# A graph layer with linear attention and experts: an order changed in the stream of node groups, and a projection moved from the node stage to the mix

## Chip, cores and metric

One Trainium2 chip, one core. The metric is the device time of one execution in microseconds. A lower time is better.

## The reference, cut to what matters

There are 6250 nodes of 256 channels and 106250 edges, sorted by destination node. The weight names are those of the kernel.

```python
xn = layernorm(x)
# graph attention, 8 heads of 32 channels
q, k, v = xn @ Wq + bq, xn @ Wk + bk, xn @ Wv + bv
e       = edge_attr @ We
alpha   = sum over a head of q[dst] * (k[src] + e) / sqrt(32)
out     = segment softmax of alpha over dst, applied to (v[src] + e), summed by dst
gnn     = out + xn @ Ws + bs                  # the skip projection
# mix: linear attention over all nodes, then a feed-forward net of width 1024
mix     = norm2(z + ff(z)), z = norm1(xn + attention(xn) @ Wo + bo)
x       = x + gnn + mix
# experts: 8 experts, each node takes its two likeliest
x       = x + sum over the two of p_e * expert_e(layernorm(x))
```

## The kernel before, in words

Four programs run one after another, each ended by a barrier of all engines. Within each, the five engines have their own instruction lists, written out by hand, and wait for one another through semaphores. Every engine runs its list in order, so an instruction that waits holds all behind it. There is no planner.

**prepare (L181), the node stage.** It walks over 49 tiles of 128 nodes. GpSimd adds x and three biases (`add_x`, L315) and looks up a row of destinations (`look_up`, L308); VectorE makes mean and variance (`moments`), ScalarE the deviation, VectorE the normalised tile (`normalise`). TensorE transposes it (`columns`, L343), and multiplies the transposed tile by six weight matrices, two at a time, in three products of 512 columns (`products`, L351, called from `step`, L360): keys and values of the mix into bank MX, keys and values of the graph attention into KV, and query and skip projection into QS. VectorE empties the banks (`keys_values`, `queries`, `mix_keys`, `mix_values`, L433 to L453); L443 adds the skip half to x plus biases. `negative`, an exponential on ScalarE and `feature` make the feature map, and TensorE adds phi(k) times v to a running state (`add_state`, L335). VectorE also finds for each node where its edges end (`find_tile`, `name_tile`, `count_edges`, L464 to L487). VectorE's order within a tile is L489 to L503. SP stores four tensors per tile and loads the tile after next (`store`, L262).

**edges_and_mix (L558).** It walks over 104 groups of 8 tiles of 128 edges. GpSimd gathers for each edge tile the rows of keys and values (L705) and of queries (L707), 16 indirect DMAs per group, into buffers for two groups. TensorE projects the edges (`project`, L774), VectorE adds, multiplies and reduces to scores (`keys_and_values`, `product`, `score`, L1032 to L1055), and later writes messages; TensorE sums them by node (`sum_nodes`, L800). Beside it runs the mix of one node tile per two groups, cut into 14 slots `s` that each engine's `mix_slot` hands out: the even group takes s = 0 to 7, the odd group 8 to 15. All of the mix's products go through one PSUM bank, M. Slot 6 multiplies by Wo, and VectorE's `residual` (L954) adds it to xn and writes y; slots 7 and 8 normalise; slot 9 transposes z; slots 10 to 13 are the feed-forward net. In slot 6 of the next tile VectorE adds the row that prepare stored (x plus skip, `mx_xs`, L981), and ScalarE's queue stores the result and loads the next row (L862 to L864). TensorE runs slots 4 to 7 at the end of a group (L835 to L838); behind them stands the next group's projection of edges.

**merge (L1157)** joins nodes whose edges cross tiles.

**experts (L1328).** First comes the stream of node groups: 7 groups of 7 node tiles. VectorE weighs the two partial sums of each node (`compare`, `weigh_parts`), adds them up (`add_up`, L1752: two multiplies, two adds and statistics over 128 x 1792 elements), ScalarE normalises, TensorE transposes in four pairs (`columns_of`, L1550) and makes the gate logits (`gates`, L1561). VectorE chooses two experts (`choose`, L1782), TensorE counts the choices (`count`, L1572), and from the counts VectorE finds each node's place (`find_places`, L1806). GpSimd then sends the rows to their places, 14 indirect DMAs per group (L1529 to L1535). VectorE's order is L1823 to L1837, TensorE's is

```python
for m in range(MACROS + 1):
    for g in range(PAIRS):
        if m < MACROS:
            columns_of(m, g)
            if g:
                gates(m, g - 1)
    if m < MACROS:
        gates(m, PAIRS - 1)
    if m:
        count(m - 1)
```

When all sends have landed, 105 slots of 128 rows go through their experts, and the two results of each node are fetched and added.

## Time and profile before

| | us |
|---|---|
| median of 3 runs (lowest, highest) | 3260.11 (3256.52, 3264.68) |
| the profiled execution's own time | 3258.49 |
| its span, from first to last instruction | 3256.8 |

Busy in the span: TensorE's multiplies 80%, VectorE 76%, GpSimd 61%, ScalarE 40%. A matmul of fp32 appears as two records in the trace. Busy shares are means over stages with different limits; a stage has to be read by itself, and in it the wait that ends last. GpSimd counts as busy only while it works on an instruction, not in the pause of about 0.3 us that the trace shows between two indirect DMAs ("issue").

### The profile page before, as it was taken

Reading aid. Unit: us, or ns where it says so; the run is one execution under the profiler, and the core shown is the slowest. Engines: PE = TensorE matmul, PEld = TensorE weight load, DVE = VectorE, ACT = ScalarE, POOL = GpSimd, SP = SyncE. Lnnn points to the kernel's source line nnn. Section 1 sums busy time; section 2 is a strip of 40 time slices with the busy share of each in tenths; the row PEclk is TensorE's granted clock in tenths of the full one; section 3 lists DMA queues with packets and bytes.
Section 4 is the critical chain, followed back from the end, with each engine's and each line's share of the span. In section 5 each row is a group of like instructions: output and inputs, shape, how many; then the busy total and the mean of one; then the engine's idle time right before and its main releaser. Section 6 shows DMA issues by size and latency. Waiting matters only on the chain. (4 is left out here: it accounts for less than half of the span.)

```text
span 3256.8 us, 50920 instructions
## 1 busy us (share of the span) xinstructions
PE 2621.3 (80%) x12684; PEld 2048.2 (63%) x12685; DVE 2464.8 (76%) x5127; ACT 1306.9 (40%) x2946; POOL 1986.8 (61%) x2061
## 2 busy tenths in 40 slices
PE   6999588888888888888888888888883133799991
PEld 3444367777676767666676766676762133699991
DVE  5888588888888888888888888888884576244444
ACT  3555044444444444444444444444431132244440
POOL 1222577777777777777777777777774556333320
PEclk8999789999999999999999999999996555899996
DMA  6444688888888888888888888988884445222226
GB/s 206 135 134 136 229 251 272 282 271 266 272 278 275 276 272 273 273 273 271 273 267 282 274 272 264 281 269 270 274 278 141 157 172 176 73 72 71 71 72 244
DMA packets 374906, 724.66 MB, mean 223 GB/s; under 512 B 51877, under 2 KB 257361, under 8 KB 361300
## 3 DMA queue, kind: packets, MB, share of 16 engines
q1 hardware_dynamic: 233060, 339.26, 36.1%
q0 software_dynamic: 120496, 364.69, 33.3%
q10 hardware_dynamic: 21312, 20.29, 1.9%
q8 instruction: 14, 0.23, 0.0%
q14 instruction: 24, 0.20, 0.0%
HBM read 528.49 MB, written 197.72 MB: 223 GB/s over the span
## 5 line engine op out<-in xcount | busy, mean ns | idle before, releaser
L705 POOL DMA_INDIRECT arena<-kv_d,arena x832 | 802.2, 964 | 254.9 <-issue 244.8
L707 POOL DMA_INDIRECT arena<-q_d,arena x832 | 802.0, 964 | 253.7 <-issue 242.7
L784 PE MATMUL banks<-arena 128*128 128x256 f32 x3328 | 792.8, 391 | 52.4 <-DMA arena<-in_edge_cols 29.8
L784 PEld LDWEIGHTS banks<-arena 128*128 128x128 f32 x3328 | 649.5, 198 | 149.4 <-issue 24.0
L810 PE MATMUL banks<-arena 128*128 128x273 f32 x1664 | 514.3, 437 | 40.5 <-ACT arena L917 30.6
L917 ACT ACTIVATE arena<-banks 128x273 f32<-128x273 f32 x832 | 321.6, 398 | 260.3 <-PE banks L810 242.8
L810 PEld LDWEIGHTS banks<-arena 128*128 128x128 f32 x1664 | 299.0, 204 | 193.4 <-ACT arena L917 144.0
L1039 DVE TENSOR_TENSOR arena<-arena,banks 128x1024 f32<-128x1024 f32 x208 | 252.5, 1214 | 144.3 <-DMA arena<-q_d,arena 124.1
L1540 POOL DMA_INDIRECT y_d<-arena x105 | 117.1, 1115 | 288.3 <-DVE arena L1881 206.6
L356 PE MATMUL banks<-arena 128*128 128x512 f32 x588 | 268.1, 606 | 10.1 <-ACT arena L400 4.7
L1041 DVE TENSOR_TENSOR banks<-arena,banks 128x1024 f32<-128x1024 f32 x208 | 255.6, 1229 | 7.2
L1053 DVE TENSOR_REDUCE arena<-arena 128x32 f32<-128x1024 f32 x208 | 252.8, 1215 | 3.6
L1048 DVE TENSOR_TENSOR arena<-banks,arena 128x1024 f32<-128x1024 f32 x208 | 253.5, 1219 | 0.3
L1103 DVE TENSOR_TENSOR arena<-arena,banks 128x1024 f32<-128x1024 f32 x208 | 246.4, 1206 | 0.0
L867 ACT ACTIVATE arena<-banks 128x256 f32<-128x256 f32 x49 | 18.8, 385 | 550.7 <-PE banks L727 550.7
L1608 PEld LDWEIGHTS banks<-arena 128*128 128x128 f32 x1680 | 207.2, 194 | 7.3 <-issue 1.0
L1608 PE MATMUL banks<-arena 128*128 128x128 f32 x1680 | 208.1, 277 | 1.2 <-ACT arena L1685 0.6
L1617 PE MATMUL banks<-arena 128*128 x840 | 198.5, 379 | 0.0
L356 PEld LDWEIGHTS banks<-arena 128*128 128x128 f32 x588 | 109.0, 192 | 138.6 <-issue 137.6
L763 PEld LDWEIGHTS banks<-arena 128*128 128x128 f32 x1568 | 190.3, 191 | 6.6
L312 POOL DMA_INDIRECT arena<-in_dst,arena x49 | 50.8, 1036 | 230.6 <-DVE arena L473 215.7
L763 PE MATMUL banks<-arena 128*128 128x128 f32 x1568 | 190.8, 274 | 0.0
(287 smaller groups left out, 3951.9 us busy)
## 6 DMA issues: line engine op xcount, KB each, us to landing
part_d<-arena SPq DMA_DIRECT2D x104, 1092.0 KB, 8.4
arena<-in_edge_cols SPq DMA_DIRECT2D x104, 1024.0 KB
arena<-slot_d SPq DMA_DIRECT2D x105, 136.0 KB, 2.1
arena<-kv_d,arena POOLq DMA_INDIRECT x832
arena<-q_d,arena POOLq DMA_INDIRECT x832
kv_d<-arena SPq DMA_DIRECT2D x49, 256.0 KB, 2.0
arena<-y_d SPq DMA_DIRECT2D x7, 1792.0 KB, 10.3
arena<-in_L_ffn_W SPq DMA_DIRECT2D x16, 512.0 KB
```

What stands on the lines that cost most here:

```text
L356: mm = eng.matmul(bank[:].rearrange("p (w n) -> p w n", w=2), xnT[b][:, c], w6[:, 2 * n:2 * n + 2, c], start=c == 0, stop=c == KD - 1)
L705: eng.indirect_dma_start(kv[b][:, t], None, kv_d, bass.IndirectOffsetOnAxis(src_c[b][:, t:t + 1].bitcast(I32), 0)).then_inc(done, 16)
L707: eng.indirect_dma_start(q[b][:, t], None, q_d, bass.IndirectOffsetOnAxis(dst_c[b][:, t:t + 1].bitcast(I32), 0)).then_inc(done, 16)
L763: mm = eng.matmul(M[:, f * P:(f + 1) * P], w1[:, c, ff * P:(ff + 1) * P], x1T[:, c], start=c == 0, stop=c == KD - 1)
L784: mm = eng.matmul(E_ps[h][:, t * D:(t + 1) * D], ea[b][:, c, e:e + P], we[:, c], start=c == 0, stop=c == KD - 1)
L810: eng.matmul(U[t % 2][:, 0:ROW], same[b][:, t], msg[b][:, t], start=True, stop=True)\
L917: eng.activation(part[b][:, t], U[t % 2][:, 0:ROW], ACT.Copy).then_inc(u_sb, 1)
L1039: eng.tensor_tensor(ve[b][:, half(h)], kv[b][:, half(h), D:], e4, ALU.add).then_inc(ve_ready, 1)
L1041: eng.tensor_tensor(e4, kv[b][:, half(h), 0:D], e4, ALU.add).then_inc(kj_ready, 1)
L1048: eng.tensor_tensor(kj[h], E_ps[h].rearrange("p (t c) -> p t c", t=HT), q[b][:, half(h)], ALU.mult)\
L1053: eng.tensor_reduce(alpha[b][:, h * HT * H:(h + 1) * HT * H], kj[h].rearrange("p t (h c) -> p (t h) c", h=H), AX, ALU.add)\
L1608: mm = eng.matmul(HP[b % 2][:, j * P:(j + 1) * P], w1s[b % 2][:, c, j * P:(j + 1) * P], xT[b % 2][:, c], start=c == 0, stop=c == KD - 1)
```

## The change

It has two parts.

The skip projection leaves the node stage. `prepare` keeps five weight matrices; its third product has only the query, 256 columns. The add of the skip half (L443) is gone. SP stores x plus biases (`xb`) instead, right after the load of x, and GpSimd's next add waits for that store. VectorE's order in a tile is new: the minimum (`negative`) directly behind `mix_keys`, `normalise` ahead of `keys_values`, `name_tile` behind that, and `mix_values` behind `queries`. In the mix, slot 7 multiplies the transposed tile by Ws into bank M once y has been written, slot 8 on VectorE adds it to the stored row, and slot 9 on TensorE waits for that add. The weight Ws is a fifteenth load at the start of the stage.

In the stream of node groups TensorE's count of the last group's choices moves from the end of a group's turn to behind the gates of its first pair. VectorE's first multiply of `add_up` becomes `weigh_messages` and stands ahead of `find_places`.

Left out below are changes of names and signatures, the list of weights, and the declaration of buffers (`w6` to `w5`, `qs` to `q`, a new `ws`) and semaphores.

```diff
@@ -250,8 +251,8 @@
             eng.dma_start(xt[1], x[P:2 * P, :]).then_inc(x_in[1], 16)
-            for w in (4, 5, 0, 1, 2, 3):
-                eng.dma_start(w6[:, w], weights[w].rearrange("(k p) n -> p k n", p=P)).then_inc(loaded, 16)
+            for w in (3, 4, 0, 1, 2):
+                eng.dma_start(w5[:, w], weights[w].rearrange("(k p) n -> p k n", p=P)).then_inc(loaded, 16)
             for w in range(7):
...
@@ -265,11 +266,12 @@
                     eng.dma_start(xt[b], x[bass.ds((i + 2) * P, P), :]).then_inc(x_in[b], 16)
+                eng.wait_ge(xb_ready, i + 1)
+                eng.dma_start(xb_d[bass.ds(i * P, P), :], xb[b]).then_inc(xb_out[b], 16)
                 eng.wait_ge(kv_sb, i + 1)
                 eng.dma_start(kv_d[bass.ds(i * P, P), :], kv[b]).then_inc(stored[b], 16)
-                eng.wait_ge(xs_sb, i + 1)
-                eng.dma_start(q_d[bass.ds(i * P, P), :], qs[b][:, 0:D]).then_inc(stored[b], 16)
-                eng.dma_start(xs_d[bass.ds(i * P, P), :], qs[b][:, D:]).then_inc(stored[b], 16)
+                eng.wait_ge(q_sb, i + 1)
+                eng.dma_start(q_d[bass.ds(i * P, P), :], q[b]).then_inc(stored[b], 16)
 
...
@@ -315,7 +318,7 @@
                 if not isinstance(i, int) or i >= 2:
-                    hold(eng, xs_sb, i - 1, passed)
+                    eng.wait_ge(xb_out[b], 16 * u)
                 eng.tensor_tensor(xb[b], xt[b], b6[:, 3], ALU.add).then_inc(xb_ready, 1)
...
@@ -348,19 +351,19 @@
 
-            def products(i, b, n, bank, done, out_of, count):
+            def products(i, b, first, wide, bank, done, out_of, count, ring):
                 eng.wait_ge(xnT_sb, i + 1)
-                if not isinstance(i, int) or i >= (2 if n == 0 else 1):
+                if not isinstance(i, int) or i >= ring:
                     eng.wait_ge(out_of, count)
                 for c in range(KD):
-                    mm = eng.matmul(bank[:].rearrange("p (w n) -> p w n", w=2), xnT[b][:, c],
-                                    w6[:, 2 * n:2 * n + 2, c], start=c == 0, stop=c == KD - 1)
+                    mm = eng.matmul(bank.rearrange("p (w n) -> p w n", w=wide), xnT[b][:, c],
+                                    w5[:, first:first + wide, c], start=c == 0, stop=c == KD - 1)
                 mm.then_inc(done, 1)
 
             def step(i, b, u, state=True):
-                products(i, b, 2, MX, mix_ps, mk_sb, 2 * i)
-                products(i, b, 0, KV[b], kv_ps, kv_sb, i - 1)
-                products(i, b, 1, QS, qs_ps, xs_sb, i)
+                products(i, b, 3, 2, MX[:], mix_ps, mk_sb, 2 * i, 1)
+                products(i, b, 0, 2, KV[b][:], kv_ps, kv_sb, i - 1, 2)
+                products(i, b, 2, 1, Q[:, 0:D], q_ps, q_sb, i, 1)
                 if not isinstance(i, int) or i < NT - 1:
...
@@ -427,20 +430,18 @@
                 if not isinstance(i, int) or i >= 2:
-                    eng.wait_ge(stored[b], 64 * u)
+                    eng.wait_ge(stored[b], 48 * u)
                 eng.tensor_scalar(xn[b], xt[b], mom[b][:, 0:1], rstd, ALU.subtract, ALU.mult).then_inc(xn_ready, 1)
 
             def keys_values(i, b, u):
                 eng.wait_ge(kv_ps, i + 1)
                 if not isinstance(i, int) or i >= 2:
-                    eng.wait_ge(stored[b], 64 * u)
+                    eng.wait_ge(stored[b], 48 * u)
                 eng.tensor_tensor(kv[b], KV[b][:], b6[:, 0:2].rearrange("p w n -> p (w n)"), ALU.add).then_inc(kv_sb, 1)
 
             def queries(i, b):
-                eng.wait_ge(qs_ps, i + 1)
-                eng.wait_ge(xb_ready, i + 1)
-                eng.tensor_tensor(qs[b][:, 0:D], QS[:, 0:D], b6[:, 2], ALU.add)
-                eng.tensor_tensor(qs[b][:, D:], QS[:, D:], xb[b], ALU.add).then_inc(xs_sb, 1)
+                eng.wait_ge(q_ps, i + 1)
+                eng.tensor_tensor(q[b], Q[:, 0:D], b6[:, 2], ALU.add).then_inc(q_sb, 1)
 
...
@@ -491,16 +492,16 @@
                 mix_keys(i, b)
-                mix_values(i, b)
                 negative(i, b)
-                keys_values(i, b, u)
                 if not isinstance(i, int) or i < NT - 1:
                     normalise(i + 1, 1 - b, u + b)
+                keys_values(i, b, u)
+                name_tile(i, b)
                 queries(i, b)
+                mix_values(i, b)
                 feature(i, b, u)
                 if not isinstance(i, int) or i >= 1:
                     count_edges(i - 1, 1 - b, u - 1 + b)
-                name_tile(i, b)
 
...
@@ -671,8 +672,8 @@
                     eng.dma_start(mx_xn, xn_d[0:P, :]).then_inc(mx_in, 16)
-                    eng.dma_start(mx_xs, xs_d[0:P, :]).then_inc(mx_xs_in, 16)
-                    for to, of in ((wq, mats[0]), (wo, mats[1]), (w1, mats[2]), (w2, mats[3])):
+                    eng.dma_start(mx_xb, xb_d[0:P, :]).then_inc(mx_xb_in, 16)
+                    for to, of in zip((wq, wo, w1, w2, ws), mats):
                         eng.dma_start(to, of.rearrange("(k p) n -> p k n", p=P)).then_inc(loaded, 16)
...
@@ -685,7 +686,7 @@
 
-        LOADS = 14 * 16
+        LOADS = 15 * 16
 
...
@@ -748,8 +749,14 @@
                     mm.then_inc(wo_ps, 1)
+                elif s == 7:
+                    eng.wait_ge(y_sb[0], k + 1)
+                    for c in range(KD):
+                        mm = eng.matmul(M[:, 0:D], xnT[:, c], ws[:, c], start=c == 0, stop=c == KD - 1)
+                    mm.then_inc(skip_ps, 1)
                 elif s == 9:
                     eng.wait_ge(z_sb[0], k + 1)
+                    eng.wait_ge(skip_sb, k + 1)
                     for c in range(KD):
...
@@ -861,7 +868,7 @@
                     if is_tile(k):
-                        eng.dma_start(mx_xs, xs_d[bass.ds(k * P, P), :]).then_inc(mx_xs_in, 16)
+                        eng.dma_start(mx_xb, xb_d[bass.ds(k * P, P), :]).then_inc(mx_xb_in, 16)
                 if s == 0 and is_tile(k):
...
@@ -977,8 +984,8 @@
                     eng.wait_ge(scaled2, k)
-                    eng.wait_ge(mx_xs_in, 16 * k)
-                    eng.tensor_tensor(mx_out, mx_out, mx_xs, ALU.add).then_inc(summed, 1)
+                    eng.wait_ge(skip_sb, k)
+                    eng.tensor_tensor(mx_out, mx_out, mx_xb, ALU.add).then_inc(summed, 1)
                 if not is_tile(k):
...
@@ -1013,6 +1020,10 @@
                     scale_and_offset(k, 0)
+                elif s == 8:
+                    eng.wait_ge(skip_ps, k + 1)
+                    eng.wait_ge(mx_xb_in, 16 * (k + 1))
+                    eng.tensor_tensor(mx_xb, M[:, 0:D], mx_xb, ALU.add).then_inc(skip_sb, 1)
                 elif s == 9:
...
@@ -1581,10 +1592,10 @@
                             gates(m, g - 1)
+                    if m and g == 1:
+                        count(m - 1)
                 if m < MACROS:
                     gates(m, PAIRS - 1)
-                if m:
-                    count(m - 1)
             eng.wait_ge(routed, 1)
...
@@ -1749,9 +1760,12 @@
 
+            def weigh_messages(m):
+                row = rows[:, tiles_of(m), :]
+                eng.tensor_tensor(messages(row), messages(row), per_head(w[:, :, 0:H], MACRO), ALU.mult)
+
             def add_up(m):
                 row, more_rows = rows[:, tiles_of(m), :], ext[m % 2]
-                eng.tensor_tensor(messages(row), messages(row), per_head(w[:, :, 0:H], MACRO), ALU.mult)
                 link(eng.tensor_tensor(messages(more_rows), messages(more_rows), per_head(w[:, :, H:], MACRO), ALU.mult))
...
@@ -1823,6 +1837,7 @@
                     weigh_parts(m)
+                    weigh_messages(m)
                 if m >= 2:
                     find_places(m - 2)
                 if m < MACROS:

```

## Rows read from the trace of the kernel before

**Rows 1.** Stretches: bounds, length, busy us (instructions) per engine, clock, DMA share, GB/s
```profile
46.00:339.00 293.00, 286.38 (x835) 136.44 (x834) 259.90 (x879) 168.67 (x231) 80.71 (x92) 0.99 0.40 134
355.00:2467.00 2112.00, 1824.87 (x8694) 1449.97 (x8694) 1809.97 (x3237) 897.01 (x2043) 1604.21 (x1664) 0.95 0.88 272
2573.00:2787.00 214.00, 69.78 (x322) 65.89 (x322) 141.89 (x419) 62.92 (x112) 131.78 (x117) 0.50 0.52 176
```

**Rows 2.** Timeline of VectorE, two tiles: start, us, line, operation [idle before, releaser]
```profile
251.10 0.43 DVE L421 BATCH_NORM_STATS2 arena<-arena 128x6 f32<-128x256 f32 x1 [0.18 <-issue]
...
255.55 0.41 DVE L443 TENSOR_TENSOR arena<-banks,arena 128x256 f32<-128x256 f32 x1
255.88 0.41 DVE L462 SCALAR_TENSOR_TENSOR arena<-arena 128x256 f32<-128x256 f32 x1
...
259.43 0.50 DVE L457 TENSOR_SCALAR arena<-arena 128x256 f32<-128x256 f32 x1
...
261.65 0.42 DVE L442 TENSOR_TENSOR arena<-banks,arena 128x256 f32<-128x256 f32 x1 [0.41 <-PE banks L356]
...
263.72 0.43 DVE L421 BATCH_NORM_STATS2 arena<-arena 128x6 f32<-128x256 f32 x1 [0.19 <-issue]
```

**Rows 3.** Timeline of TensorE, the products of two tiles
```profile
256.20 5.41 PE L356 MATMUL banks<-arena 128*128 128x512 f32 x12 [0.18 <-ACT arena L400]
...
262.38 5.41 PE L356 MATMUL banks<-arena 128*128 128x512 f32 x12
```

**Rows 4.** Line L705, half the gathers: duration ns min/median/max, first and last start
```profile
L705 POOL DMA_INDIRECT arena<-kv_d,arena x832: 953/957/1328, 355.2 to 2464.3; - x167
```

**Rows 5.** VectorE's waits, 440 to 2410 us: total us, times, longest
```profile
DVE arena L1039 <- DMA arena<-q_d,arena: 81.7, 48, 4.6
...
DVE arena L1039 <- PE banks L784: 20.0, 9, 2.8
```

**Rows 6.** Timeline of TensorE in the edge stage, two pairs of groups
```profile
875.51 2.08 PE L749 MATMUL banks<-arena 128*128 128x256 f32 x4 [0.47 <-ACT arena L882]
...
1403.36 1.13 PE L749 MATMUL banks<-arena 128*128 128x256 f32 x4 [0.47 <-ACT arena L882]
1404.33 3.62 PE L784 MATMUL banks<-arena 128*128 128x256 f32 x16
...
1410.03 0.38 PE L754 MATMUL banks<-ident,arena 128*128 128x128 f32 x2
```

**Rows 7.** Timeline of VectorE in the edge stage, the same second pair
```profile
1404.53 0.42 DVE L958 TENSOR_TENSOR arena<-banks,arena 128x256 f32<-128x256 f32 x1 [0.80 <-PE banks L749]
...
1412.25 0.42 DVE L1019 TENSOR_TENSOR arena<-arena 128x256 f32<-128x256 f32 x1
...
1421.06 0.21 DVE L1097 COPY arena<-banks 128x64 f32<-128x64 f32 x1
...
1427.75 1.22 DVE L1039 TENSOR_TENSOR arena<-arena,banks 128x1024 f32<-128x1024 f32 x1 [2.44 <-DMA arena<-q_d,arena]
```

**Rows 8.** Timeline of VectorE in the stream of node groups
```profile
2636.66 0.28 DVE L1749 TENSOR_TENSOR arena<-arena 128x112 f32<-128x112 f32 x1
2643.07 0.22 DVE L1810 COPY arena<-banks 128x56 f32<-128x56 f32 x1 [6.13 <-PE banks L1575]
...
2644.71 2.02 DVE L1754 TENSOR_TENSOR arena<-arena 128x1792 f32<-128x1792 f32 x1
...
2669.38 0.22 DVE L1810 COPY arena<-banks 128x56 f32<-128x56 f32 x1 [6.07 <-PE banks L1575]
```

**Rows 9.** Timeline of TensorE there: gates of a first pair
```profile
2661.22 1.79 PE L1568 MATMUL banks<-arena 128*128 128x8 f32 x8
```

**Rows 10.** Timeline of GpSimd there: first send, one beside a multiply, last send
```profile
2619.41 1.95 POOL L1533 DMA_INDIRECT slot_d<-arena  x1 [22.48 <-DVE arena L1818]
...
2649.82 1.76 POOL L1533 DMA_INDIRECT slot_d<-arena  x1 [0.30 <-issue]
...
2785.30 0.97 POOL L1533 DMA_INDIRECT slot_d<-arena  x1 [0.30 <-issue]
```

More of the change, by code:

```diff
@@ L140, in build @@
         xn_d = dram("xn_d", [NP, D])
-        xs_d = dram("xs_d", [NP, D])
+        xb_d = dram("xb_d", [NP, D])
         x1_d = dram("x1_d", [NP, D])
@@ L165, in build @@
                 Carve(arena, ARENA), x, dst, (src_cols, dst_cols, prev_cols),
[L166 removed]
+                (L0_gnn_Wk, L0_gnn_Wv, L0_gnn_Wq, L0_mix_Wk, L0_mix_Wv),
                 (L0_gnn_bk, L0_gnn_bv, L0_gnn_bq, L0_gnn_bs, L0_mix_bk, L0_mix_bv, L0_mix_ln2_b),
[L168 removed]
+                kv_d, q_d, xn_d, xb_d, extra_d)
         stage(edges_and_mix, ident, eps, src_t, dst_t, (rank_f, first_f, name_f), state, Carve(arena, ARENA), wide,
                       dst, edge_cols, L0_gnn_We,
[L171 removed]
+                      (L0_mix_Wq, L0_mix_Wo, L0_mix_W1, L0_mix_W2, L0_gnn_Ws), (L0_mix_bq, L0_mix_b1),
                       (L0_mix_bo, L0_mix_ln1_g, L0_mix_ln1_b, L0_mix_b2, L0_mix_ln2_g),
[L173 removed]
+                      kv_d, q_d, xn_d, xb_d, x1_d, part_d)
         work = ARENA - NT * ROW
@@ L181, in prepare @@
 def prepare(nc, sem, psum, ident, eps, src_t, dst_t, tables, state, node_f, last_i, carve, x, dst, cols, weights, biases,
-            kv_d, q_d, xn_d, xs_d, extra_d):
-    w6 = carve(6, KD, D)
+            kv_d, q_d, xn_d, xb_d, extra_d):
+    w5 = carve(5, KD, D)
     b6 = carve(7, D)
@@ L191, in prepare @@
     kv = [carve(2 * D) for _ in range(2)]
-    qs = [carve(2 * D) for _ in range(2)]
+    q = [carve(D) for _ in range(2)]
     mk = [carve(D) for _ in range(2)]
@@ L220, in prepare @@
         "pa_stats", "pa_mom", "pa_std", "pa_rstd", "xn_ready"))
-    xnT_ps, xnT_sb, kv_ps, qs_ps, mix_ps, acc_done = (sem(n) for n in (
-        "xnT_ps", "xnT_sb", "kv_ps", "qs_ps", "mixkv_ps", "state_added"))
-    kv_sb, xb_ready, xs_sb, mk_sb, neg_sb, exp_sb, phi_sb = (sem(n) for n in (
-        "kv_sb", "xb_ready", "xs_sb", "mixk_sb", "neg_sb", "exp_sb", "phi_sb"))
+    xnT_ps, xnT_sb, kv_ps, q_ps, mix_ps, acc_done = (sem(n) for n in (
+        "xnT_ps", "xnT_sb", "kv_ps", "q_ps", "mixkv_ps", "state_added"))
+    kv_sb, xb_ready, q_sb, mk_sb, neg_sb, exp_sb, phi_sb = (sem(n) for n in (
+        "kv_sb", "xb_ready", "q_sb", "mixk_sb", "neg_sb", "exp_sb", "phi_sb"))
     stored = [sem(f"pa_stored{b}") for b in range(2)]
+    xb_out = [sem(f"xb_out{b}") for b in range(2)]
     bias_made = sem("bias_made")
@@ L232, in prepare @@
     nodes_in = [sem(f"nodes_in{b}") for b in range(2)]
-    T, KV, QS, MX, A0, A1 = (psum[0], psum[6]), (psum[1], psum[7]), psum[2], psum[3], psum[4], psum[5]
+    T, KV, Q, MX, A0, A1 = (psum[0], psum[6]), (psum[1], psum[7]), psum[2], psum[3], psum[4], psum[5]
     HALF = TILES // 2
@@ L280, in _ @@
             for b in range(2):
-                eng.wait_ge(stored[b], 64 * ((NT + 1 - b) // 2))
+                eng.wait_ge(stored[b], 48 * ((NT + 1 - b) // 2))
+                eng.wait_ge(xb_out[b], 16 * ((NT + 1 - b) // 2))
             eng.wait_ge(extra_out, 16)
@@ L376, in _ @@
             mm.then_inc(ends_ps, 1)
-            eng.wait_ge(loaded, 6 * 16)
+            eng.wait_ge(loaded, 5 * 16)
             eng.wait_ge(ends_sb, 1)
@@ L558, in edges_and_mix @@
 def edges_and_mix(nc, sem, psum, ident, eps, src_t, dst_t, tables, state, carve, wide, dst, edge_cols, We, mats,
-                  columns, rows, kv_d, q_d, xn_d, xs_d, x1_d, part_d):
+                  columns, rows, kv_d, q_d, xn_d, xb_d, x1_d, part_d):
     we = carve(KD, D)
@@ L614, in edges_and_mix @@
         "y_sb", "y_stats", "y_mom", "y_std", "y_rstd", "y_off", "z_sb"))
-    scaled2 = sem("mx_scaled2")
+    scaled2, skip_ps, skip_sb = sem("mx_scaled2"), sem("mx_skip_ps"), sem("mx_skip_sb")
     def seen(v, n=1):
```

10 lines of the change are left out of this document (3 added, 7 removed).

## The prediction

> **What bounds the kernel now.** I read the busy times by stretch first, because the chain of waits follows only the last third and the four programs of the kernel run one after another: what a stage loses or gains adds to the end. [rows 1] give three stretches that the change touches. In the stream of nodes TensorE is busy 286 of 293 us and VectorE 260, so two engines are near their limit. In the edge stage TensorE and VectorE both stand at some 86%, and GpSimd, which looks less loaded, has all its 1664 gathers to issue. In the stream of node groups nobody is full: VectorE 142 of 214 us, TensorE 70, at half clock. So the timelines have to say which wait ends last in each.
>
> Node stream. Two tiles take 263.72 - 251.10 = 12.62 us on VectorE, which stands still only at the queries of every second tile, 0.41 us for TensorE [rows 2]. TensorE turns round in 6.18 us where VectorE is not late [rows 3], against 6.31 on average. The two are coupled, with TensorE slightly ahead as the bound.
>
> Edge stage. Gathers run from 355.2 to 2464.3 at about 0.96 us each [rows 4]; 1664 in 2110 us is one per 1.27 us, so GpSimd is issuing all the time and sets the pace: 32 gathers, 40.6 us per pair of groups. VectorE waits for them at its first add, 81.7 + 20.0 = 101.7 us over 48 pairs (the second line names TensorE, but its product ended long before; it is the same gather) [rows 5]. That is a slack of 2.1 us per pair and the number that the moved skip projection must not use up.
>
> Group stream. VectorE ends its weights at 2636.9 and then stands 6.13 us until TensorE has counted, which it does behind all transposes and gates of the next group; from count to count 26.31 us [rows 8]. GpSimd's sends start at 2619.41 and end at 2785.30 + 0.97 [rows 10]; the experts wait for the last one.
>
> **Node stream, part by part.** Gone on VectorE is the add of the skip half, a slot of 255.88 - 255.55 = 0.33 us per tile [rows 2]. The minimum now stands straight behind the add that it reads and waits for its end, 0.42 us for an add of that shape instead of a slot of 0.33: +0.1. VectorE's own work in a pair is 12.62 less the 0.41 shown and about 0.2 of smaller hesitations, an estimate from the same rows: 12.0; less 0.66, plus 0.2, gives 11.5. The minimum at 259.43 took 0.50 us while GpSimd added x; the lookup and add now start earlier in the tile, which may give back 0.2. I take 11.4, or 5.7 per tile.
>
> TensorE loses half of its third product. Twelve passes of 512 columns run in 5.41 us [rows 3]; a pass of 256 columns takes 3.62 / 16 = 0.23 [rows 6] instead of 5.41 / 12 = 0.45, so four of them save 0.9. Its turn is then 5.3, below VectorE's 5.7, and VectorE paces. The values for the mix now leave PSUM last, behind the queries; TensorE's next mix product waits for that, but transposing and copying take it about as long anyway. The saving is 1.2 us for each of 23 pairs, 28 us, plus about 2 us for one weight load fewer ahead of the stream and a shorter last tile: **-30 us**. Bounds: the slot alone, 0.33 x 46 = -15; TensorE's pace, (6.31 - 5.3) x 46 = -46. I stay near VectorE's sum because its rows are complete. SP still issues five transfers per tile (x plus bias in place of skip), the new one earlier, right behind the load of x; GpSimd's add now waits for that store, issued more than a tile earlier. Cover: one whole tile of buffering; if gone, the load of the tile after next is late.
>
> **Edge stage.** Per tile, thus per pair of groups, come four passes of 256 columns on TensorE (0.9 us) and one PSUM add on VectorE (0.33 to 0.42). One more weight load is issued once at the start, behind the first edges on SP's queue; the row load on ACT's queue keeps its place with other contents. What matters is two waits in TensorE's order. First, the skip product stands behind the residual: TensorE, done with the output projection, is held until VectorE's add at 1404.53 has ended at 1404.95, then multiplies; the projection of edges that started at 1404.33 [rows 6, 7] starts some 1.6 us later, and all sums behind it. Second, the transposes of z at 1410.03 wait for the skip add, which sits where the gain multiply starts, 1412.25 [rows 6, 7]: 2.7 us late. Down the odd group nothing in TensorE's queue gives this back, so the weights that VectorE copies at 1421.06 are due about 2.7 us later; VectorE itself arrives 0.33 later and waits about 1.5. In all 1.8 us, against 2.44 idle before the first add at 1427.75 [rows 7] and 2.1 on average. So I take **0**, narrowly. Ends: below nothing is excluded because GpSimd paces; above, where TensorE runs at half speed (four such passes took 2.08 instead of 1.13 [rows 6]) the hold is 2.6 us, 0.5 too much in 48 pairs, +24 us.
>
> **Group stream.** The count moves behind the first pair's gates. In the group at hand these end at 2661.22 + 1.79 [rows 9], and the two counting products of 56 columns have 2.3 us from there. VectorE is through its weights at 2636.94, one period of 26.31 later at 2663.3; the 2.02 us multiply that now precedes finding places [rows 8] carries it to 2665.3. The whole 6.13 goes and VectorE's period is 20.2. The count also waits for the choices, which VectorE makes ahead of its weights, so earlier; the transposes behind it start one count later, and the reader of their gates stands behind three more multiplies and adds on VectorE.
>
> Now GpSimd is late next: 14 sends at 0.97 + 0.30 are 17.8 us, and a send beside one of VectorE's big operations takes 1.76 [rows 10], +0.79, four times a group: 21.0. It starts 6.13 - 2.02 = 4.1 earlier, 2615.3, and has 98 sends: 124.5 us, plus 19 big operations (three left in the first period, four in each of four more) x 0.79 = 15. End 2754.5 to 2756.5, the larger with stray collisions, against 2786.3: **-30 us**. The Trainium skill, page SBUF — State Buffer, section Who interferes with whom, infers that an elementwise operation on two tensors takes only the shared read interface and leaves descriptor generation alone. The row disagrees, and the row decides; by the page GpSimd would need 17.8, VectorE would pace, and the gain would be some 36.
>
> **Sum.** 3258.49 (the profiled execution, of which 3256.8 is span) - 30 + 0 - 30 = 3198.5; the median shown lies 1.6 above that execution, so 3200.
>
> **Rivals.** (1) The edge stage turns from GpSimd to the VectorE-TensorE loop: 2.3 to 3 us per pair instead of 1.8. For it: the slack is only 2.1, and gathers jitter. Against: the last four groups carry no mix and absorb several us, and TensorE's slow spells follow its idle stretches, which shrink. +10 to +40: 3210 to 3240; chance 0.17, of which 0.03 lies beyond +70.
>
> (2) In the node stream VectorE and TensorE take turns: the keys wait for their product, the product for the late values. Tile 6.0 instead of 5.7, gain 14 + 2: 3214; 0.10. Against: by the order above the product has 0.2 to 0.3 us to spare, little.
>
> (3) Slower: TensorE's clock falls in the node stream, because it now waits in every tile. At the lower level the products take 9.0 us instead of 5.41 - 0.9 = 4.5, a tile about 10: (10 - 6.3) x 46 = +170 instead of -30, 3400. It decides once some 14 of 48 tiles run at 1.2 GHz. For it: rows 6 show a slow spell in a stage with waits. Against: that stage still has a granted clock of 0.95 [rows 1]. Chance 0.03. The Trainium skill, page TensorE: Matmul & The Clock Gate, section A second HAM failure mode: psum-queue depth-cycling, tells of a kernel whose short idle stretches between groups of matmuls made the clock swing.
>
> (4) The count doesn't do what it says: it ends later than VectorE asks, and half the wait stays. Period 23: gain 13, so 3217; 0.06.
>
> **How the numbers follow.** My case has 0.64: node stream -18 to -40, groups -25 to -36, edges up to +10, hence 3184 to 3218; the predicted time is its middle. The range runs up to 3236 to take in (2), (4) and most of (1). A measurement here can tell about 0.3%, 10 us, from no change. Slower takes (3) and the tail of (1), 0.06; same 0.02, the part of (1) that just cancels the gains; faster 0.92.
>
> **What would show it.** Node stream: pair of tiles near 11.4 us, no idle at the queries, TensorE waiting for the values' copy. Edge stage: first to last gather still near 2110 us, VectorE's gather wait near zero, a new wait at the weights' copy. Groups: no wait before finding places, GpSimd's sends without gaps, last one about 30 us nearer to the first. It is wrong if the gathers stretch beyond 2120 us, or if a tile stays above 6 us.

## The result, and the profile after

The kernel after takes 3211.86 us (median of 4 runs, 3208.49 to 3214.01) against 3262.39 (3256.52 to 3265.71) before, a ratio of 0.9845 with a 95% interval of 0.9832 to 0.9857: 50 us less. A gain was forecast, with 3200 as the likeliest time and 3184 to 3236 as the range.

The profiled executions differ by 44.9 us of span, 3256.8 against 3211.9 (the one before lies 3.9 us below its median, the one after 1.8 above). The starts of GpSimd's indirect DMAs cut that into stages:

| us | before | after | difference | forecast |
|---|---|---|---|---|
| start to first gather (node stage) | 355.2 | 331.0 | -24.2 | -30 |
| first to last gather (edge stage) | 2110.3 | 2114.8 | +4.5 | 0 |
| last gather to first send | 153.9 | 152.7 | -1.2 | -4.1 |
| first to last send (group stream) | 165.9 | 141.8 | -24.1 | -26 to -28 |
| last send to end | 471.5 | 471.6 | +0.1 | 0 |

The busy times of the three stretches after, same columns as [rows 1] (the engines stand in the order TensorE, its weight loads, VectorE, ScalarE, GpSimd; the rows call them PE, PEld, DVE, ACT, POOL):

```profile
46.00:316.00 270.00, 250.17 (x835) 134.82 (x834) 254.10 (x837) 168.60 (x231) 82.84 (x93) 0.99 0.45 146
...
331.00:2447.00 2116.00, 1873.46 (x8895) 1468.82 (x8895) 1828.71 (x3288) 898.05 (x2046) 1608.88 (x1664) 0.95 0.88 272
2552.00:2742.00 190.00, 69.29 (x322) 65.88 (x322) 141.70 (x419) 62.93 (x112) 136.58 (x129) 0.50 0.61 205
```

In the node stage VectorE is now the fuller engine, 254 of 270 us, and TensorE has 20 us to spare; the granted clock stayed at 0.99, so nothing came of the rival of a falling clock. In the group stream GpSimd's busy share rose from 62% to 72%, with the same 98 sends in a shorter stretch.

**Node stage.** VectorE's timeline, two tiles ("answers [rows 2]" means: the same place in the kernel after):

```profile
199.90 0.42 DVE L424 BATCH_NORM_STATS2 arena<-arena 128x6 f32<-128x256 f32 x1
...
202.12 0.29 DVE L458 TENSOR_SCALAR arena<-arena 128x256 f32<-128x256 f32 x1
...
205.08 0.71 DVE L486 SCALAR_TENSOR_TENSOR arena<-arena,node_f 128x127 f32<-128x127 int32 x1
...
211.52 0.42 DVE L424 BATCH_NORM_STATS2 arena<-arena 128x6 f32<-128x256 f32 x1
```

Two tiles take 211.52 - 199.90 = 11.62 us, against 12.62 before; that is 5.81 per tile. No wait for TensorE is left among them. But the last operation on destinations, L486, takes 0.71 us; in the kernel before the same operation (there L485) took 0.344 to 0.352 in all 49 tiles. What runs beside it is GpSimd's lookup, with the add of x close behind. TensorE (answers [rows 3]) and GpSimd at that place:

```profile
204.42 4.56 PE L359 MATMUL banks<-arena 128*128 128x512 f32 x12 [0.44 <-DVE arena L453]
...
210.20 4.56 PE L359 MATMUL banks<-arena 128*128 128x512 f32 x12 [0.43 <-DVE arena L453]
```

```profile
204.57 1.02 POOL L315 DMA_INDIRECT arena<-in_dst,arena  x1 [4.02 <-DVE arena L474]
205.62 0.75 POOL L322 TENSOR_TENSOR arena<-arena 128x256 f32<-128x256 f32 x1
```

TensorE waits 0.43 us in every tile for the mix values to leave their bank. The lookup lies at 204.57 to 205.59 because the tile is now named in the middle of VectorE's turn and not at its end.

**Edge stage.** The gathers of keys and values (answers [rows 4]), VectorE's waits over 416 to 2390 us (answers [rows 5]), and one pair of groups on TensorE and on VectorE (answers [rows 6, 7]):

```profile
L706 POOL DMA_INDIRECT arena<-kv_d,arena x832: 953/960/1355, 331.0 to 2444.6; - x167
```

```profile
DVE arena L1108 <- PE banks L805: 98.0, 49, 3.4
...
DVE arena L1050 <- issue: 20.4, 43, 0.5
...
DVE arena L1050 <- DMA arena<-q_d,arena: 1.4, 3, 0.5
```

```profile
1389.72 2.08 PE L755 MATMUL banks<-arena 128*128 128x256 f32 x4 [0.52 <-DVE arena L965]
...
1398.77 0.38 PE L761 MATMUL banks<-ident,arena 128*128 128x128 f32 x2
```

```profile
1408.86 0.23 DVE L1108 COPY arena<-banks 128x64 f32<-128x64 f32 x1 [2.66 <-PE banks L805]
...
1413.60 1.22 DVE L1050 TENSOR_TENSOR arena<-arena,banks 128x1024 f32<-128x1024 f32 x1 [0.48 <-issue]
```

VectorE's wait for gathers went from 81.7 us to 1.4, and a wait of 2.0 us per pair for the weights took its place. GpSimd still issues gather on gather: from the first start to the last end it stands for 507.1 us before and 506.9 after, always in pauses of some 0.30 us. The 4.5 us by which the stage grew are longer gathers, 1608.9 us busy after against 1604.2 before [rows 1]. The median on this line, 960 ns against 957 [rows 4], is no mark of the change: a second execution of the kernel after has 957.

**Group stream.** VectorE, TensorE and GpSimd (answers [rows 8 to 10]):

```profile
2595.99 0.21 DVE L1824 COPY arena<-banks 128x56 f32<-128x56 f32 x1
...
2616.15 0.21 DVE L1824 COPY arena<-banks 128x56 f32<-128x56 f32 x1
...
2617.79 2.02 DVE L1769 TENSOR_TENSOR arena<-arena 128x1792 f32<-128x1792 f32 x1
```

```profile
2591.99 1.79 PE L1579 MATMUL banks<-arena 128*128 128x8 f32 x8
2593.63 0.65 PE L1585 MATMUL banks<-arena 128*128 128x56 f32 x2
2594.08 0.63 PE L1586 MATMUL banks<-arena 128*128 128x56 f32 x2
```

```profile
2598.58 1.95 POOL L1544 DMA_INDIRECT slot_d<-arena  x1 [18.39 <-DVE arena L1832]
...
2604.91 0.97 POOL L1544 DMA_INDIRECT slot_d<-arena  x1 [0.30 <-issue]
...
2617.38 0.97 POOL L1544 DMA_INDIRECT slot_d<-arena  x1 [0.30 <-issue]
2618.66 1.99 POOL L1544 DMA_INDIRECT slot_d<-arena  x1 [0.31 <-issue]
...
2740.35 0.97 POOL L1544 DMA_INDIRECT slot_d<-arena  x1 [0.30 <-issue]
```

VectorE no longer waits before it finds places; from one to the next it is 20.16 us instead of 26.31. From the first send to the last GpSimd has no pause but its 0.30. The count ends at 2594.08 + 0.63 = 2594.71.

### The profile page after: what moved, and what is told of

Its sections match the earlier page's. It is cut to its first block and busy times, and to the rows that moved or that the text cites. A ratio compares the mean times of both kernels' runs of the same rounds, so it can differ in the third digit from the quotient of the medians.

```text
span 3211.9 us, 51357 instructions
## 1 busy us (share of the span) xinstructions
PE 2629.6 (82%) x12880; PEld 2064.9 (64%) x12881; DVE 2474.5 (77%) x5127; ACT 1306.5 (41%) x2946; POOL 1991.7 (62%) x2061
## 5 line engine op out<-in xcount | busy, mean ns | idle before, releaser
L791 PE MATMUL banks<-arena 128*128 128x256 f32 x3328 | 801.8, 394 | 42.7 <-DMA arena<-in_edge_cols 30.1
L817 PE MATMUL banks<-arena 128*128 128x273 f32 x1664 | 485.1, 414 | 50.1 <-ACT arena L924 34.4
L359 PE MATMUL banks<-arena 128*128 128x512 f32 (+1 forms) x588 | 226.7, 535 | 23.7 <-DVE arena L453 20.5
L777 PE MATMUL banks<-arena 128*128 128x256 f32 x784 | 182.9, 385 | 0.0
```

The source lines that it names most:

```text
L359: mm = eng.matmul(bank.rearrange("p (w n) -> p w n", w=wide), xnT[b][:, c], w5[:, first:first + wide, c], start=c == 0, stop=c == KD - 1)
L791: mm = eng.matmul(E_ps[h][:, t * D:(t + 1) * D], ea[b][:, c, e:e + P], we[:, c], start=c == 0, stop=c == KD - 1)
L817: eng.matmul(U[t % 2][:, 0:ROW], same[b][:, t], msg[b][:, t], start=True, stop=True)\
```

## The experiments

Each kernel was profiled once and timed beside the kernel before on the same chip. The table gathers all of them. Its times in us are read from the profiled executions; a ratio is the kernel's time over that of the kernel before, with its 95% interval. "Last messages" is the end of VectorE's last large operation of the edge stage.

| kernel | ratio [95%] | first gather | gathers, first to last | first gather to VectorE's last messages | sends, first to last |
|---|---|---|---|---|---|
| before | 1 | 355.2 | 2110.3 | 2129.9 | 165.9 |
| after | 0.9845 [0.9832, 0.9857] | 331.0 | 2114.8 | 2137.2 | 141.8 |
| stream_alone | 0.9908 [0.9891, 0.9924] | 356.9 | 2106.7 | 2129.5 | 141.5 |
| skip_alone | 0.9931 [0.9914, 0.9947] | 331.9 | 2117.8 | 2137.7 | 165.7 |
| count_alone | 0.9832 [0.9816, 0.9848] | 330.2 | 2115.3 | 2134.3 | 140.8 |
| count_alone_2 | 0.9841 [0.9827, 0.9854] | 331.7 | 2114.8 | 2138.3 | 140.8 |
| multiply_alone | 0.9897 [0.9880, 0.9913] | 330.5 | 2109.6 | 2133.1 | 156.2 |
| after_again | 0.9846 [0.9830, 0.9863] | 329.7 | 2110.1 | 2130.1 | 141.7 |
| skip_twice | 0.9860 [0.9843, 0.9876] | 329.5 | 2116.8 | 2140.3 | 141.8 |
| no_skip | 0.9833 [0.9817, 0.9850] | 328.1 | 2108.8 | 2131.4 | 141.7 |
| name_last | 0.9847 [0.9831, 0.9863] | 331.4 | 2113.2 | 2133.1 | 141.8 |
| apart | 0.9805 [0.9792, 0.9818] | 320.5 | 2116.0 | 2135.7 | 141.9 |
| apart_count | 0.9795 [0.9782, 0.9809] | 318.2 | 2114.3 | 2133.3 | 141.1 |

### The two halves by themselves

stream_alone is the kernel before with the new order in the stream of node groups and nothing else of the change:

```diff
+                    if m and g == 1:
+                        count(m - 1)
                 if m < MACROS:
                     gates(m, PAIRS - 1)
-                if m:
-                    count(m - 1)
...
                     weigh_parts(m)
+                    weigh_messages(m)
```

skip_alone is the kernel before with all the rest of the change and without these lines.

> The kernel before with the order in the stream of node groups alone (count behind the first pair's gates, first multiply ahead of finding places); node stage and mix as before. Theory: the three stages only add up, so this takes the stream's whole share, 28 us of 3261: median 3233, sends from first to last 142 us instead of 166, first gather still near 355, gathers from first to last near 2109, and the last gather lands 3.6 us after its start as before. Rival: part of what the stream gained in the profile came from what the skip projection's move left behind (another phase of the engines); then sends from first to last stay above 150 and the median above 3240.

Measured: 3229.42 us, ratio 0.9908, that is some 30 us less than the kernel before (the medians, 3229.42 and 3261.43, differ by 32); sends 141.5. The theory holds, and so does its size. One detail does not: VectorE could use the last gather only 7.05 us after its start, not 3.6, though the edge stage is that of the kernel before.

> The kernel before with the skip projection's move and the new order of the node stage alone; the stream of node groups as before. Theory: -24 in the node stage, +7.5 in and behind the edge stage (gathers 2109 to 2113.6 first to last, last landing 3.0 later), stream 166 us: median 3244. Rival: the 7.5 are what two executions differ by anyway; then gathers last 2109 to 2111, the last one lands 3.6 us after its start, and the median is 3237.

Measured: 3238.81 us, ratio 0.9931, 23 us less; first gather at 331.9. The verdict is mixed: gathers took 2117.8, as in the theory and beyond, while the last one landed 3.6 us after its start, as in the rival, and the total lies nearer to the rival's 3237 than to 3244. The 2117.8 do not speak for the theory, though. In this execution GpSimd paused six times for 0.9 to 1.8 us instead of 0.30, 6.5 us more in all, and the profile names nothing that it waited for; the kernel after has no such pause. One of the six:

```profile
2066.17 0.95 POOL L708 DMA_INDIRECT arena<-q_d,arena  x1 [1.78 <-issue]
```

The late last landing is no mark of the change either, since stream_alone has it and skip_alone not. The two halves together, 0.9908 - (1 - 0.9931) = 0.9839, make up the whole change's 0.9845 within its interval: neither takes from the other.

### Which of the two edits in the group stream does the work

count_alone is the kernel after with

```diff
                 if m < MACROS:
                     weigh_parts(m)
-                    weigh_messages(m)
                 if m >= 2:
                     find_places(m - 2)
                 if m < MACROS:
+                    weigh_messages(m)
                     add_up(m)
```

and multiply_alone the kernel after with

```diff
                         if g:
                             gates(m, g - 1)
-                    if m and g == 1:
-                        count(m - 1)
                 if m < MACROS:
                     gates(m, PAIRS - 1)
+                if m:
+                    count(m - 1)
```

> The kernel after with finding places ahead of the first multiply again; only the count is early. Theory: the count ends 0.7 us after VectorE asks for it, so VectorE waits 0.7 instead of 6.1 per group, sends start about 1.3 earlier than in the kernel after, and GpSimd paces all the same: within 3 us of the kernel after (3209 to 3215), sends 142 us first to last. Rival: the early multiply does a part of the work; then VectorE waits 2 us or more per group, sends last 148 or more, and the time is some 6 to 10 us above the kernel after.

> The kernel after with the count at the end of a group's turn again; only the multiply is early. Theory: VectorE still waits 6.1 - 2.0 = 4.1 us per group, its period is 24.3 and it paces: sends 155 us first to last, first send 4 us later than in the kernel after, some 16 us above the kernel after (about 3228). Rival: GpSimd's collisions with VectorE's large operations were what mattered, and the multiply moved out of their way does most of it: sends 148 or less.

Measured: 3205.92 us (0.9832) and 3227.51 us (0.9897). VectorE's timeline at the counts, first of count_alone, then of multiply_alone:

```profile
2589.64 0.22 DVE L1824 COPY arena<-banks 128x56 f32<-128x56 f32 x1 [0.80 <-PE banks L1586]
...
2610.55 0.22 DVE L1824 COPY arena<-banks 128x56 f32<-128x56 f32 x1 [0.78 <-PE banks L1586]
```

```profile
2595.09 0.22 DVE L1824 COPY arena<-banks 128x56 f32<-128x56 f32 x1 [4.00 <-PE banks L1586]
...
2619.33 0.22 DVE L1824 COPY arena<-banks 128x56 f32<-128x56 f32 x1 [3.98 <-PE banks L1586]
```

With the early count alone VectorE waits 0.8 us per group (0.7 was read off the kernel after), and that costs nothing, since GpSimd paces: sends 140.8 against 141.8. Its time lies 3 us below the 3209 to 3215 expected. With the early multiply alone 4.0 us stay (4.1 expected), VectorE's period is 24.24, and sends last 156.2. So the count does the work. The early multiply fills a wait of 0.8 us with 2.02 us of work, thus delays each group's places by 1.2, and nothing is gained by it. The traces say that it costs a little: from VectorE's last messages to the last send it is 268.5 to 269.3 us in the three profiled executions with the early count alone (two of them from the last set of runs) and 269.7 to 272.5, on average 2.5 more, in the seven with both edits. Whether that shows in the total was asked again in the last runs.

### What the skip projection cost the edge stage

skip_twice is the kernel after with

```diff
-                    for c in range(KD):
+                    for c in list(range(KD)) * 2:
                         mm = eng.matmul(M[:, 0:D], xnT[:, c], ws[:, c], start=c == 0, stop=c == KD - 1)
```

in slot 7. no_skip has neither that product nor the add of slot 8 (its output thus lacks the skip projection):

```diff
-                elif s == 7:
-                    eng.wait_ge(y_sb[0], k + 1)
...
-                    mm.then_inc(skip_ps, 1)
...
-                    eng.wait_ge(skip_sb, k + 1)
...
-                    eng.wait_ge(skip_sb, k)
+                    eng.wait_ge(mx_xb_in, 16 * k)
...
-                elif s == 8:
...
-                    eng.tensor_tensor(mx_xb, M[:, 0:D], mx_xb, ALU.add).then_inc(skip_sb, 1)
```

after_again is the kernel after, unchanged, beside them.

> The kernel after once more, beside the three that follow, to see what one execution differs from another. Both theories: median 3209 to 3214, first gather near 331, gathers 2110 to 2118 first to last.

> The kernel after with the skip product of slot 7 done twice over into the same bank (four more passes of 256 columns per node tile; the result is the same). Theory: the skip projection has used up the slack of the edge stage, so 1.1 us more per pair of groups lengthens it: VectorE's wait for its weights 3.1 instead of 2.0, gathers 2140 to 2165 first to last, +25 to +50. Rival: GpSimd still has slack to give, and what the stage lost is something else (gathers that collide with VectorE's operations, or what executions differ by): gathers below 2122, the time within 6 us of the kernel after.

> The kernel after with the skip product (slot 7) and its add (slot 8) left out and no wait for them: the output lacks the skip projection. Theory: the 3 to 8 us by which the edge stage is longer in the kernels with the moved projection come from those two; then from the first gather to VectorE's last messages it is 2129 to 2131 as in the kernel before, VectorE waits some 2 us per pair at its first add again, and the time is 4 to 8 below the kernel after. Rival: they are what executions differ by; then 2133 to 2138 here too and no gain.

Measured: 3206.59, 3213.15 and 3203.24 us. First, two executions of the same kernel after had 2114.8 and 2110.1 us from first to last gather, so a single difference of 4 us says little. Second, the doubled product cost 6.6 us, not 25 to 50, and the intervals of the two ratios overlap: the theory that the slack is used up falls, and the rival's bounds hold (gathers 2116.8, below 2122; the total just outside its 6). Of the 6.7 us by which these gathers took longer, some 4 are three pauses of GpSimd like those of skip_alone. TensorE's waits for the skip add and VectorE's for its weights, over 440 to 2390 us, show where the extra went; after_again, then skip_twice:

```profile
PE banks L761 <- DVE arena L1026: 31.2, 31, 1.3
...
DVE arena L1108 <- PE banks L805: 87.3, 48, 3.0
```

```profile
PE banks L761 <- DVE arena L1026: 3.0, 8, 0.9
...
DVE arena L1108 <- PE banks L805: 109.2, 48, 3.2
```

Some 54 us of passes were added (48 times 1.13 us at the shorter duration of [rows 6]); 28 of them went into TensorE's wait for the skip add, which was there anyway, and 22 made VectorE's wait for its weights longer (87.3 to 109.2), of which 15 came off its wait for gathers (17.6 to 2.8). Without the skip, VectorE waits for gathers again, in the same stretch:

```profile
DVE arena L1040 <- DMA arena<-q_d,arena: 81.3, 52, 3.3
```

Third, no_skip settles little: its stage from first gather to last messages, 2131.4, is as the theory had it, but after_again beside it has 2130.1, and its time lies 3.3 us below that of after_again, with overlapping intervals, where 4 to 8 were expected. So all kernels have to be taken together. That stage is 2129.5 to 2131.4 in the three without the moved projection and 2130.1 to 2138.3, on average 2134.8, in the nine that do it once: about 4.5 us more. Counted in GpSimd's timeline, gathers of over 0.99 us are 72 to 78 in the three and 77 to 92 in the nine, and what they take beyond 0.957 us is 9.7 to 11.6 against 12.3 to 14.2: some 3 us of the 4.5, and the two ranges do not touch. The rest is of the size by which executions of one kernel differ: the mean of all other gathers is 958.4 ns in the kernel after and 956.1 in after_again, which alone makes 3.6 us. That the long gathers meet VectorE's operations more often is a reading of these counts; which operation of the mix does it was not tried.

### The slow operation on destinations

name_last is the kernel after with the tile named at the end of VectorE's turn, as in the kernel before:

```diff
                 keys_values(i, b, u)
-                name_tile(i, b)
                 queries(i, b)
...
                     count_edges(i - 1, 1 - b, u - 1 + b)
+                name_tile(i, b)
```

> The kernel after with the naming of the tile again last in VectorE's turn, so that GpSimd's lookup of destinations runs beside the statistics of the next tile instead of beside VectorE's last operation on destinations (0.71 us there, 0.35 in the kernel before). Theory: the two collide, and apart the operation takes 0.35 again: tile 5.80 - 0.36 = 5.44, TensorE's own turn being 5.3; -17 us in the node stage, or -7 if the wait for TensorE takes back half; median 3194 to 3204, first gather 314 to 324. Rival: the 0.71 is not the lookup's doing (another wait, or the add of x that follows it); then the tile stays at 5.8 and the time within 3 us of the kernel after.

Measured: 3208.58 us, ratio 0.9847, first gather at 331.4: no gain, though the operation is short again. The row of L486 in name_last, then two minima from its VectorE timeline:

```profile
L486 DVE SCALAR_TENSOR_TENSOR arena<-arena,node_f x49: 340/345/348, 45.6 to 326.2; 128x127 f32<-128x127 int32 x49
```

```profile
201.87 0.40 DVE L458 TENSOR_SCALAR arena<-arena 128x256 f32<-128x256 f32 x1
...
207.41 0.69 DVE L458 TENSOR_SCALAR arena<-arena 128x256 f32<-128x256 f32 x1
...
211.31 0.43 DVE L424 BATCH_NORM_STATS2 arena<-arena 128x6 f32<-128x256 f32 x1 [0.19 <-issue]
```

GpSimd does it, as the theory had it, but not by the lookup alone. In the kernel after, L486 takes 0.71 us or more in exactly the 46 tiles in which GpSimd's add of x follows close behind the lookup. In the last two tiles with a lookup no add follows, and L486, 0.5 and 0.7 us into it (0.51 in the steady tiles), keeps its 0.34; it is so in all eight profiled executions with this order. One of the two in the kernel after, GpSimd and VectorE:

```profile
314.85 1.02 POOL L315 DMA_INDIRECT arena<-in_dst,arena  x1 [3.98 <-DVE arena L474]
```

```profile
315.36 0.34 DVE L486 SCALAR_TENSOR_TENSOR arena<-arena,node_f 128x127 f32<-128x127 int32 x1
```

So the add has a part in it, though by the trace it begins only at 205.62, 0.54 us after L486; name_last moved both, and no run moves one alone. And behind a later lookup GpSimd's add of x (201.37 to 202.11 and 207.22 to 207.95 in this profile) now lies beside the minimum, which takes 0.40 and 0.69 us in place of 0.29, and there is a pause of 0.19 at the loop's end. The pair of tiles stays at 11.67 (199.64 to 211.31). One collision had been exchanged for another; the kernel before had that one too, 0.50 at the second minimum of [rows 2].

So both were moved. apart is the kernel after with

```diff
                 mix_keys(i, b)
+                name_tile(i, b)
                 negative(i, b)
...
                 keys_values(i, b, u)
-                name_tile(i, b)
                 queries(i, b)
```

on VectorE, and in GpSimd's `add_x` one more wait:

```diff
+                eng.wait_ge(stats, i + 1)
                 eng.tensor_tensor(xb[b], xt[b], b6[:, 3], ALU.add).then_inc(xb_ready, 1)
```

apart_count has the order of count_alone besides.

> The kernel after with GpSimd's two operations of the node stage put beside VectorE operations that they did not slow so far: the tile is named between the mix keys' add and the minimum, so that the lookup runs beside the adds out of PSUM, and the add of x waits for the first statistics of its tile, so that it runs beside the comparison of 832 ends. Theory: what the tile lost was the collision each time (0.36 us at the last operation on destinations; when that was avoided, 0.1 and 0.4 at the minimum of every tile), so both gone leave 5.40 to 5.45 us per tile instead of 5.80: median 15 to 18 us below the kernel after. Rival: VectorE's own work was only hiding a turn of VectorE and TensorE (values out of the bank, products, queries) of about 5.8; then both operations take their short time and the tile stays above 5.7, the time within 4 us of the kernel after.

> As the one before, and in the stream of node groups finding places stands ahead of the first multiply again. Theory: the gains add up, 1 to 3 us below the one before, thus 16 to 21 below the kernel after. Rival: nothing from the second part beyond what executions differ by.

> The kernel after with finding places ahead of the first multiply, a second time, beside the others. Theory: 1 to 3 us below the kernel after, since the sends start 1.3 earlier and nothing is lost: a ratio to the kernel before of 0.983 to 0.985.

Measured: 3202.26 us (0.9805), 3197.63 us (0.9795) and 3213.19 us (0.9841), beside a kernel before of 3264.5. Rows of apart: the last operation on destinations, the minimum, two tiles on VectorE, a product of TensorE:

```profile
L487 DVE SCALAR_TENSOR_TENSOR arena<-arena,node_f x49: 345/346/349, 49.5 to 314.9; 128x127 f32<-128x127 int32 x49
```

```profile
L459 DVE TENSOR_SCALAR arena<-arena x49: 293/294/296, 23.1 to 306.4; 128x256 f32<-128x256 f32 x49
```

```profile
199.96 0.42 DVE L425 BATCH_NORM_STATS2 arena<-arena 128x6 f32<-128x256 f32 x1
...
211.01 0.42 DVE L425 BATCH_NORM_STATS2 arena<-arena 128x6 f32<-128x256 f32 x1
```

```profile
204.45 4.56 PE L360 MATMUL banks<-arena 128*128 128x512 f32 x12 [0.18 <-DVE arena L454]
```

Both operations take their short time in all 49 tiles, two tiles take 11.05 us, 5.53 each, and the first gather starts 10.5 us earlier than in the kernel after. The ratio is 0.0040 below that of the kernel after, 13 us; 15 to 18 were expected, since 5.40 to 5.45 per tile were. The collisions are the cause of that loss: the interval of apart, 0.9792 to 0.9818, lies wholly below both of the kernel after. Of the last 0.1 us of the tile, 0.07 is a pause of 0.15 us at the loop's end in every second tile, which the kernel after does not show; the rest was not followed up. apart_count lies another 0.0010 lower, inside the intervals. Its interval, 0.9782 to 0.9809, lies wholly below both of the kernel after (0.9832 to 0.9857 and 0.9830 to 0.9863), so it beats both kernels. count_alone, over its two sets, is 0.0004 and 0.0013 below the kernel after: not slower, and the few us that the traces show are likely but not settled in the total.

## Why the prediction was right, point by point

**The bounds.** Read stage by stage, they were the right ones: VectorE paces the node stage, GpSimd the edge stage and the group stream. The time lies inside the range of the main case, 3184 to 3218. The gain was 50 us where 60 were forecast. In the profiled executions it was 44.9; three terms share 12 of the 15 us that are missing there. The other 3 are the end of the edge stage, from the last gather to VectorE's last messages, 22.4 us instead of 19.6. That is no mark of the change: this stretch took 19.0 to 23.5 us in the profiled kernels, 22.8 and 22.5 in two without the moved projection.

**Node stage: -24.2 instead of -30.** The wait at the queries went, VectorE paces and TensorE waits for the values, as forecast. The tile is 5.81, not 5.7. The step that was mis-sized is the sum of VectorE's turn. It took every kept operation at its old duration, and of the collisions with GpSimd it saw the one that would go (the 0.50 at the minimum [rows 2]) but not that naming the tile earlier puts the lookup and the add behind it beside L486: 0.37 us more in a tile, 17 us in 46. That most of it did not show was luck: the rest of the turn came out shorter than summed (11.62 - 0.74 = 10.88 per pair against 11.4). The working took 0.41 us of waiting and 0.2 of hesitations off a pair; from start to start, over 15 pairs before and 17 after, the operation ahead of the queries (`normalise`) lost 0.71 and `name_tile`, which stood at the loop's end, 0.28. apart, with the collision gone, gained 13 us. Rival (2), turns of VectorE and TensorE, did not come true: VectorE has no wait for TensorE in the steady tiles.

**Edge stage: +4.5 instead of 0.** The signs came as named: gathers below 2120, VectorE's gather wait near zero, a new wait at the weights. The working was too tight, though: 1.8 us of 2.1 used up. Another 1.1 us cost at most 0.14 per pair (skip_twice), because half of it went into TensorE's new wait for the skip add. What was left out is that the pacing engine's own instructions can get longer: its gathers took 4.7 us more in all than in the kernel before, and 4.7 more on average over the kernels above (1607.5 with the moved projection, 1602.8 without). Some 3 us of that are clear of what executions differ by, as said above; that the skip product or its add causes them is likely, not shown. "GpSimd paces, so 0" holds for waits, not for the length of GpSimd's own instructions.

**Group stream: -28.1 instead of -30.** The wait of 6.13 us is gone, VectorE's period is 20.16 (20.2 forecast). Against VectorE's last messages of the edge stage, the first send came 4.0 us earlier (130.3 after them instead of 134.3; 4.1 forecast). GpSimd then needed 141.8 + 0.97 = 142.7 us, where 124.5 + 15 = 139.5 to 141 were summed: 22 sends were long, the 19 foreseen and three more, and 20 of them took 1.70 to 1.99 us where 1.76 was put in. The prediction gave the two edits one price; count_alone shows that the count is worth all of it. On the disputed rule the trace decides as before: the Trainium skill, page SBUF — State Buffer, section Who interferes with whom, infers that an operation on two tensors leaves descriptor generation alone. In the kernel after, the 19 sends that begin beside VectorE's multiplies and adds of 128 x 1792 take 1.72 to 1.99 us and sends beside its statistics 0.97. By the prediction's sum this no longer decides much: without those collisions GpSimd would need 17.8 us per group, and VectorE, at 20.16, would pace instead.

**The rivals.** No wait in the edge stage turned into +10 us (rival 1), the clock of the node stage stayed at 0.99 (rival 3), and the count came early enough (rival 4). The whole change does what it says.

## What to carry to other kernels

When an instruction is moved in one engine's list, redraw what lies beside it on the engine that it releases: VectorE and GpSimd slow one another at certain pairs of operations, and a collision that goes in one place may come in another. In most of the collisions here the operation that began second was the one that lost, so a few tenths of a microsecond decide which engine pays. Two edits that remove the same wait are not worth twice as much; read from the trace when the awaited result is there, and the second edit shows as needed or not. Where a stage is paced by one engine, a hidden cost can still come in as longer instructions of that engine.

## What was not expected of the hardware

Which of the two engines loses a collision changed with the place, and the loss can be read off the overlap. Beside VectorE's multiplies and adds of 2.02 us it is GpSimd's send. In the kernel after, each of the 19 sends that began while one of them ran ended 0.84 to 0.88 us behind its end, 1.72 to 1.99 us after its own start. The 8 sends that had begun 0.34 to 0.41 us ahead of such an operation took 0.97 or 0.98, and the operation kept its 2.02 or 2.03. Both kinds stand in the rows above: the send at 2617.38 came ahead of the multiply at 2617.79, the send at 2618.66 behind it. In the node stage it is VectorE. Each minimum that began while GpSimd's add ran ended 0.16 us behind the add's end, in the kernel before (0.48 to 0.51 us long) and in name_last (up to 0.71), while the add kept its 0.73 to 0.74. So in these pairs a collision costs a little less than what is left of the operation that came first.

The Trainium skill, page SBUF — State Buffer, section Who interferes with whom, says that whoever comes first holds the ports that the two engines share, and that issue order and not the kind of operation decides who is blocked. These rows agree: VectorE's multiply was running (2597.62 to 2599.64) when the first long send began at 2598.58, and the add (207.22) before the minimum (207.41). L486 does not fit so simply: it takes 0.71 us, 0.20 behind the lookup's end, but the lookup alone leaves it at 0.34. Two shorter operations of VectorE between the lookup's start and L486, at 204.61 and 204.81, kept their 0.28 and 0.34 us. What holds L486 up is open.

Neither the adds out of PSUM, which run beside the lookup in apart, nor the comparison of 832 ends, which begins there while GpSimd's add runs, grew longer: 0.41 to 0.42 and 0.68 for the adds, 1.08 for the comparison, as in the kernel after. The comparison began second, like the minimum, and lost nothing, so the kind of operation matters too.
